# One chain of indirect adds onto the output in a routed expert layer, with token numbers found in another order

**Profile.** One profiled execution on the slowest core, in us unless ns is written; L12 is line 12 of the kernel. 1 busy time (PEld: TensorE's weight loads), 2 busy tenths in 40 slices (PEclk: granted clock), 3 DMA queues, 4 the chain that ended last, 5 costly groups with the idle time before them and its releaser, 6 DMA issues.

```text
span 320.9 us, 6480 instructions
## 1 busy us (share of the span) xinstructions
PE 253.4 (79%) x2120; PEld 200.3 (62%) x2120; DVE 224.9 (70%) x689; ACT 198.9 (62%) x581; POOL 159.9 (50%) x163
## 2 busy tenths in 40 slices
PE   1879999998673786679999999999999946449910
PEld 1546666666542564568888888888887823249910
DVE  4363788888948565788988989898886178794310
ACT  3036788888823354678888888888887525416700
POOL 0423234447905105567777667776774172063771
PEclk9995999999999798999999999999999987857975
DMA  7992000000200000000000000000000022011334
GB/s 242 412 431 94 3 3 0 2 2 2 68 0 0 2 0 0 0 3 1 2 2 0 3 1 2 2 0 2 2 3 0 3 66 69 2 36 28 33 33 74
DMA packets 7904, 13.07 MB, mean 41 GB/s; under 512 B 704, under 2 KB 6208, under 8 KB 7488
## 3 DMA queue, kind: packets, MB, share of 16 engines
q1 hardware_dynamic: 6320, 11.06, 9.3%
q0 software_dynamic: 1552, 1.61, 3.4%
HBM read 10.54 MB, written 2.65 MB: 41 GB/s over the span
## 4 chain that ended last, share of the span: by engine, by line
PE 59%; DVE 18%; issue 10%; ACT 4%; POOL 3%; DMA 3%; SPq 0%; POOLq 0%; ACTq 0%; DVEq 0%
PE high L538 6%; PE pair L506 6%; PE low L527 5%; PE high L496 5%; PE high L514 4%; PE high L342 3%; DVE neg_max L716 3%; PE high L639 3%; DVE hits L1020 3%; PE pair L331 2%; PE low L311 2%; PE low L473 2%; PE low L471 2%; PE low L472 2%; POOL head_rstd L1352 2%
## 5 line engine op out<-in xcount | busy, mean ns | idle before, releaser
L1352 POOL TENSOR_TENSOR head_rstd<-head_var,minus_half 128x8 f32<-128x8 f32 x32 | 52.4, 1637 | 15.9 <-DVE head_var L906 15.9
L1358 POOL TENSOR_TENSOR prob<-prob,rinv 128x512 f32<-128x512 f32 x32 | 33.3, 1040 | 26.9 <-DVE rinv L931 26.9
L1192 ACT ACTIVATE prob<-pair,neg_max 128x128 f32<-128x128 f32 x128 | 36.4, 374 | 2.7 <-DVE neg_max L895 2.6
L895 DVE TENSOR_REDUCE neg_max<-pair 128x4 f32<-128x512 f32 x32 | 22.1, 691 | 12.9 <-PE pair L506 12.3
L1094 ACT ACTIVATE prob<-pair,neg_max 128x128 f32<-128x128 f32 x88 | 25.1, 389 | 9.0 <-DVE neg_max L716 9.0
L496 PE MATMUL high<-const_sb,qkn 128*128 128x128 f32 x128 | 20.2, 281 | 7.9 <-DVE qkn L912 7.9
L1287 POOL TENSOR_TENSOR rope_a<-qk,const_sb 128x256 f32<-128x256 f32 x8 | 5.8, 729 | 39.6 <-DVE qk L701 39.6
L1324 POOL TENSOR_TENSOR rstd<-var_eps,minus_half 128x4 f32<-128x4 f32 (+1 forms) x5 | 5.7, 1138 | 37.4 <-DVE var_eps L762 29.8
L1184 ACT ACTIVATE qkT<-high,q_bias,q_gain 128x256 f32<-128x256 f32 x32 | 18.1, 564 | 8.8 <-DVE qkT L919 8.6
L506 PE MATMUL pair<-qkT 64*128 64x128 f32 x256 | 22.9, 297 | 0.4 <-ACT prob L1192 0.3
L925 DVE TENSOR_REDUCE rsum<-prob 128x4 f32<-128x512 f32 x32 | 21.7, 677 | 2.2 <-ACT prob L1192 2.2
(11 more groups left out here) (238 smaller groups left out, 725.4 us busy)
## 6 DMA issues: line engine op xcount, KB each, us to landing
fc1s_sb<-in_fc1s SPq DMA_DIRECT2D x1, 2048.0 KB, 14.4
fc2s_sb<-in_fc2s SPq DMA_DIRECT2D x1, 2048.0 KB, 18.5
wqk_sb<-in_wqk SPq DMA_DIRECT2D x1, 1024.0 KB, 8.1
tokens<-zx SPq DMA_DIRECT2D x1, 544.0 KB, 3.4
x_sb<-in_x SPq DMA_DIRECT2D x1, 512.0 KB, 4.2
fc_w_sb<-in_fc_w SPq DMA_DIRECT2D x2, 256.0 KB, 6.0
wv_sb<-in_wv SPq DMA_DIRECT2D x1, 512.0 KB, 8.9
wout_sb<-in_wout SPq DMA_DIRECT2D x1, 512.0 KB, 10.0
```

The costliest lines, as they stand in the source:

```text
L895: dve.tensor_reduce(neg_max[:, g, :].rearrange("p (a i) -> p a i", a=2), s1_pair, AX, ALU.max, negate=True).then_inc(max1_done, 1)
L1192: ex = act.activation(prob[:, g, (2 * i + a) * L:(2 * i + a + 1) * L], s1_ps[a][:, i * L:(i + 1) * L], ACT.Exp, bias=neg_max[:, g, 2 * a + ...
L1352: pool.tensor_tensor(head_rstd[:], head_var[:], minus_half[:], ALU.pow).then_inc(hrstd_done, 1)
L1358: pool.tensor_tensor(p, p, bc(rinv[:, g, :], [P, HG, L], 2), ALU.mult).then_inc(normed1, 1)
```

**Starting point.**

| what | value |
| --- | --- |
| time, median of 3 runs | 324.71 us (324.46 to 326.35) |
| time of the profiled execution | 322.74 us |
| its span | 320.9 us |
| mean granted TensorE clock over the span | 0.924 of full speed |
| TensorE matmul busy | 253.4 us (79%) |
| VectorE busy | 224.9 us (70%) |
| ScalarE busy | 198.9 us (62%) |
| GpSimd busy | 159.9 us (50%) |
| first gather begins | 282.70 us |
| first indirect add begins | 296.88 us |
| last indirect add begins | 310.83 us |
| join of `odd` onto `out` begins | 314.62 us |

**Computes.**

```python
tok = x.reshape(-1, d)                       # 1024 x 128
gate = softmax(tok @ Wgate.T)                # 1024 x 8
vals, idx = top_k(gate.T, 128)               # 8 x 128
idx_flat = idx.T.reshape(-1)
w = vals.T
g = _ln(tok[idx_flat], mlp_g, mlp_b).reshape(128, 8, d)
y = gelu(einsum('ked,ehd->keh', g, fc1s) + b1s)
y = (einsum('keh,edh->ked', y, fc2s) + b2s) * w[..., None]
tok = tok.at[idx_flat].add(y.reshape(-1, d))
```

**Change tried.** All eight adds go onto `out`, each waiting for the one before it. The scratch, its zero store and the join are gone. The last gather is issued after the first add. VectorE saves the last expert's token numbers after the first `yw`. TensorE runs matmuls on constants ahead of and between the first `find_ids`, their result unused, and interleaves the other `find_ids` and `rowsT` differently.

```diff
 @block.sync
-            sp.wait_ge(zero_set, 1)
-            sp.dma_start(t["odd"].rearrange("(t p) c -> p t c", p=P), bc(zero[:], [P, NT, C], 1)).then_inc(zero_stored, 16)
...
-            sp.wait_ge(zero_stored, 16)
             sp.wait_ge(x_stored, 16)
-            sp.wait_ge(s_out, 16)
+            sp.wait_ge(added, 16 * E)
 @block.tensor
+            def keep_busy(n):
+                for i in range(n):
+                    pe.matmul(bank[0][:, 0:2 * P], ones_b[:], same_b[:].rearrange("p a k -> p (a k)"), start=True, stop=True)
...
+            keep_busy(6)
             for e in range(NG):
                 find_ids(e)
+                if e + 1 < NG:
+                    keep_busy(5)
             pe.wait_ge(s_moe, 48)
             rowsT(0)
+            find_ids(NG)
+            rowsT(1)
             for e in range(E + 1):
-                if e + NG < E:
-                    find_ids(e + NG)
-                if e + 1 < E:
-                    rowsT(e + 1)
                 if e < E:
                     hidden_e(e)
+                if e + NG + 1 < E:
+                    find_ids(e + NG + 1)
+                if e + 2 < E:
+                    rowsT(e + 2)
                 if e > 0:
                     out_e(e - 1)
 @block.vector
-            save_ids(E - 1)
             for e in range(E):
...
                 dve.scalar_tensor_tensor(yw[:, e, :], ...).then_inc(yw_done, 1)
+                if e == 0:
+                    save_ids(E - 1)
 @block.gpsimd
-            pool.memset(zero[:], 0.0).then_inc(zero_set, 1)
...
-            for e in range(E):
+            def fetch(e):
                 pool.wait_ge(ids_done, e + 1)
                 pool.indirect_dma_start(xg[:, e, :], None, token_rows, ...).then_inc(gathered[e], 16)
+            def add_back(e):
+                pool.wait_ge(yw_done, e + 1)
+                wait(pool, added, 16 * e)
+                pool.indirect_dma_start(out_rows, ..., yw[:, e, :], None, compute_op=ALU.add).then_inc(added, 16)
+            for e in range(E - 1):
+                fetch(e)
             pool.wait_ge(x_stored, 16)
-            pool.wait_ge(zero_stored, 16)
-            for e in range(E):
-                pool.wait_ge(yw_done, e + 1)
-                wait(pool, added[e % 2], 16 * (e // 2))
-                pool.indirect_dma_start(sums[e % 2], ..., yw[:, e, :], None, compute_op=ALU.add).then_inc(added[e % 2], 16)
-            for odd in range(2):
-                pool.wait_ge(added[odd], 16 * (E // 2))
-            pool.dma_start(sums[0], sums[1], accum_op=ALU.add, max_dma_last_dim=4096).then_inc(s_out, 16)
+            add_back(0)
+            fetch(E - 1)
+            for e in range(1, E):
+                add_back(e)
```

More of the change, by code:

```diff
@@ L167, in program @@
         iota_b, same_b = sb("iota_b", [P], BF16), sb("same_b", [2, P], BF16)
-        prior_b, ids_b, zero = sb("prior_b", [2, B * E], BF16), sb("ids_b", [B, 2], BF16), sb("zero", [C])
+        prior_b, ids_b = sb("prior_b", [2, B * E], BF16), sb("ids_b", [B, 2], BF16)
         with ExitStack() as whole:
@@ L193, in program @@
         xg = sb("xg", [E, ROW])
-        token_rows, sums = t["tokens"], (t["out"].rearrange("b t c -> (b t) c"), t["odd"])
+        token_rows, out_rows = t["tokens"], t["out"].rearrange("b t c -> (b t) c")
         xgT = sb("xgT", [2, CAP])
@@ L229, in program @@
         slots_ready, slots_done, s_done, cast_done = sem("slots_ready"), sem("slots_done"), sem("s_done"), sem("cast_done")
-        zx_done, zero_set, rows_stored, x_stored, zero_stored = sem("zx_done"), sem("zero_set"), sem("rows_stored"), sem("x_stored"), sem("zero_stored")
+        zx_done, rows_stored, x_stored = sem("zx_done"), sem("rows_stored"), sem("x_stored")
         ids_ready, ids_done, xgT_ready, xgT_done = sem("ids_ready"), sem("ids_done"), sem("xgT_ready"), sem("xgT_done")
-        gathered, added = [sem(f"gathered{e}") for e in range(E)], [sem("added_even"), sem("added_odd")]
+        gathered, added = [sem(f"gathered{e}") for e in range(E)], sem("added")
         hidE_ready, hidE_done, y_ready, yw_done = sem("hidE_ready"), sem("hidE_done"), sem("y_ready"), sem("yw_done")
@@ L238, in program @@
         s_const, s_qkv_w, s_rows, offsets_done = sem("const_loaded"), sem("qkv_w_loaded"), sem("rows_loaded"), sem("offsets_done")
-        s_out = sem("out_stored")
         qkv_ps, z_ps, kT_ps = bank[0][:, 0:3 * C], bank[0][:, 3 * C:], bank[0][:, 0:L]
@@ L608, in _ @@
                 mm.then_inc(totalled, 1)
-                for i in range(6):
-                    pe.matmul(bank[0][:, 0:2 * P], ones_b[:], same_b[:].rearrange("p a k -> p (a k)"), start=True, stop=True)
+                keep_busy(6)
             pe.wait_ge(masksT_done, 2)
@@ L1373, in _ @@
             pool.wait_ge(rows_stored, 16)
-            for e in range(E):
+            def fetch(e):
                 pool.wait_ge(ids_done, e + 1)
                 pool.indirect_dma_start(xg[:, e, :], None, token_rows, bass.IndirectOffsetOnAxis(ids[:, e:e + 1], 0)).then_inc(gathered[e], 16)
-            pool.wait_ge(x_stored, 16)
-            pool.wait_ge(zero_stored, 16)
-            for e in range(E):
-                pool.wait_ge(yw_done, e + 1)
-                wait(pool, added[e % 2], 16 * (e // 2))
-                pool.indirect_dma_start(sums[e % 2], bass.IndirectOffsetOnAxis(ids[:, e:e + 1], 0), yw[:, e, :], None, compute_op=ALU.add).then_inc(added[e % 2], 16)
-            for odd in range(2):
-                pool.wait_ge(added[odd], 16 * (E // 2))
-            pool.dma_start(sums[0], sums[1], accum_op=ALU.add, max_dma_last_dim=4096).then_inc(s_out, 16)
+            def add_back(e):
+                pool.wait_ge(yw_done, e + 1)
+                wait(pool, added, 16 * e)
+                pool.indirect_dma_start(out_rows, bass.IndirectOffsetOnAxis(ids[:, e:e + 1], 0), yw[:, e, :], None, compute_op=ALU.add).then_inc(added, 16)
+            for e in range(E - 1):
+                fetch(e)
+            pool.wait_ge(x_stored, 16)
+            add_back(0)
+            fetch(E - 1)
+            for e in range(1, E):
+                add_back(e)
 def constants():
@@ L1465 @@
     t["tokens"] = nc.dram_tensor("tokens", (B * L, C + E), F32, kind="Internal").ap()
-    t["odd"] = nc.dram_tensor("odd", (B * L, C), F32, kind="Internal").ap()
     program(nc, t)
```

**Forecast.** The prediction took GpSimd's queue of indirect adds to set the end: 292.5 + 7 x 3.7 + 3.2 + 1.0 = 322.6 against a span of 320.9, 1.7 us longer, so 326.4 us, range 324.0 to 328.4.

**Effect.** Change in run time: +2.3%.

| kernel | time, median | span of the profiled execution |
| --- | --- | --- |
| before | 325.53 us (324.46 to 326.52, 4 runs) | 320.9 us |
| changed | 332.38 us (331.56 to 333.18, 4 runs) | 330.8 us |

The ratio is 1.0227, with a 95% interval of 1.0184 to 1.027 (the two medians alone give 1.021): the change makes the kernel slower, by 1.8 to 2.7%.

The account below looks back on a forecast made before the run.

Parts of the forecast that it names:

- What is removed: At the kernel's end: the join goes, 6.3 us from 314.62 to the end; the zero store lies far ahead of it.
- The step of the chain: GpSimd's eight adds in one dependent chain: 3.7 us from add to add, with bounds of 3.5 and 4.0 us.
- The first add: Start of GpSimd's adds: at 292.5 us, 4.4 us earlier, after the last masks, seventh numbers, a gather's issue and two gaps.
- The end: After the last add starts: 3.2 us for it to land and about 1.0 us of closing.
- The experts' work is hidden: Earlier experts' work ahead of the adds: hidden, since results need only stay ahead of 3.7 us steps.
- The strongest other way out: In the add chain: an add alone in flight releases the next in 3.2 us, giving 322.9 us; no chance of its own.

**Why the prediction was wrong.**

The prediction was 326.4 us, 0.5% slower, in a range of 324.0 to 328.4; the kernel took 332.38 us, 2.1% more than the kernel before (325.53 us). The direction was right, the size was not, and slower by over 1% had been given 0.23.

**The main cause.** One chain of eight indirect adds replaces two alternating ones, and a chain lets only one add be in flight: the next one waits until it has landed. An add then costs its whole way, 4.09 us, where before two adds shared 4.02 us. With the single chain put into the kernel before and nothing else changed, the time rose from 325.84 to 334.62 us (ratio 1.0284, 1.021 to 1.0358). With the two chains and the join put back into the changed kernel it was 324.97 us, 7.4 less. The join that the chain saves costs 6.3 us once; the seven steps of the chain cost 28.6 us against 13.95 from first to last add before, 14.7 more. The head start of 3.7 us for the first add and the missing join do not make up for that.

**What is removed: right.** The join took 6.3 us from its start at 314.62 to the end, as counted. The zero store was taken to lie far ahead of the end and to be worth nothing; with the store alone put back into the changed kernel it took 332.27 us, which shows no difference.

**The step of the chain: the step that failed.** The prediction bounded it by 3.5 us (landing and a short gap) and 4.0 us (what a chain took before) and took 3.7. It measured 4.09. The trace before had the answer. The chain on the output stepped in 4.02 us while adds of the other chain ran between; GpSimd was idle 0.56 us ahead of such an add and only 0.33 ahead of the other, so the first was held by its own chain, not by the engine, which would have been ready after 2 x (1.55 + 0.30) = 3.7 us. The landings show it too: each add of both chains starts 0.73 to 0.80 us after the landing of the one before it on its own tensor, the same delay as in a single chain. So taking the other chain away could free nothing. To put the step below 4.0 us was to assume that the two chains slowed each other. With the chain alone put into the kernel before, the step is 4.06 us: 3.2 to 3.3 to land, 0.05 until the wait is released, 0.71 until the next add starts. The 3.79 us between the last add and the join misled me because the join is another kind of DMA: it started 0.53 us after the release, where an indirect add takes 0.71. Seven steps of 0.39 us are 2.7 us. This alone takes the forecast to 329.1 us, outside its range; its upper bound of 4.0 us for the step was also too low.

**The first add: right in kind, too early.** It was forecast 4.4 us earlier, set by the last masks, the seventh numbers, a gather's issue and two gaps of 0.3 us. Measured from the first gather it came 3.7 us earlier (10.5 against 14.2 us). The first result waited for TensorE and not for the masks: VectorE had finished masks, numbers and the weighted bias by 296.11 and stood 0.65 us until `out_e` was done at about 296.7. The first `yw` was then done at 297.11, just as the seventh gather's issue ended, and the add started 0.86 us after it, where the forecast had put a gap of 0.3. Together this is some 0.7 us of the sum. For the first matmuls of the first expert the constant matmuls bought nothing. The busy time by stage of the changed kernel, and then of the kernel before, shows it:

```profile
285.00:289.00 4.00, 2.94 (x39) 2.00 (x39) 4.00 (x26) 0.00 (x0) 1.25 (x2) 0.88 0.01 2
289.00:293.00 4.00, 2.93 (x26) 2.21 (x25) 4.00 (x27) 0.92 (x2) 3.09 (x4) 0.50 0.20 52
```

```profile
281.00:285.00 4.00, 1.12 (x24) 0.87 (x24) 4.00 (x27) 0.00 (x0) 2.00 (x2) 0.50 0.07 19
285.00:289.00 4.00, 2.95 (x26) 2.62 (x27) 4.00 (x25) 0.92 (x2) 3.08 (x4) 0.50 0.20 52
```

The granted clock is 0.88 while the token numbers are found, where the kernel before had 0.50 at the same stage (281 to 285 us), but it is back at 0.50 when the first expert begins, as it was in the kernel before from 285 to 289 us. The first eight matmuls of the first expert take 1.92 us in the changed kernel and 1.91 before:

```profile
291.82 1.92 PE L639 MATMUL high<-xgT,fc1s_sb 128*128 128x128 f32 x8
```

```profile
287.06 1.91 PE L639 MATMUL high<-xgT,fc1s_sb 128*128 128x128 f32 x8
```

The last eight matmuls behind the first result took 1.06 us, against 1.77 before, so there the clock was up. Whether that comes from the constant matmuls or from the new order no run separates.

**The end: right.** From the last add to the end of the span it was 330.8 - 326.59 = 4.2 us, as in the sum.

**The experts' work is hidden: right.** The last `yw` is done at 310.0 us, when only three of the eight adds have started.

**The strongest other way out, a next add 3.2 us after the one before:** no trace shows it; the shortest step in the changed kernel is 3.96 us, and even with half of the rows the step was 3.73.

Together the last stage grew by 5.15 us and not by 1.7: 2.7 from the step and 0.7 from the first add. That would have made 329.9 us out of the 324.71 that the forecast started from. Of the other 2.5 us, 1.1 are that starting value, as the kernel before has a median of 325.84 us over 13 later runs. The remaining 1.4 us lie ahead of the experts or in the spread between executions. Taking from each kernel's median time what its trace shows from first gather to end leaves

| kernel | median us | first gather to end us | left us |
| --- | --- | --- | --- |
| before | 325.84 | 38.2 | 287.6 |
| changed | 332.38 | 43.35 | 289.0 |
| chain alone | 334.62 | 46.2 | 288.4 |
| chains put back | 324.97 | 36.8 | 288.2 |
| zero store put back | 332.27 | 43.8 | 288.5 |

The last column differs by 1.4 us at most, with one trace for each, and the kernels with and without the store stand 0.5 us apart. The profiled execution of the kernel before is the odd one, with 322.74 - 38.2 = 284.5. So the 4.75 us by which the first gather is later in the changed kernel's trace are mostly that one execution's higher clock, which was luck. Whether the changed program loses a further 1 us or so there is left open.

**What to carry to other kernels.**

A chain of dependent indirect adds is a chain of round trips: count its step from start to start of one chain, as the trace shows it, and not from landing to landing with a guessed gap. Halving the rows of an add saved only a tenth of its step, so trimming rows gains little. A second chain with a join at the end won here by 7.4 us with eight adds; against a join of 6.3 us, paid once, it needs enough adds. Fewer and larger adds were not tried. Before comparing two traces place by place, compare them over the stages that the change cannot reach: a difference there is noise between executions and is not to be put down to the change.

**What the hardware showed that was not expected.**

- An indirect add of 128 rows of 512 bytes takes 4.06 to 4.09 us from start to start in a chain; with 64 rows 3.73 us. The Trainium skill, "DMA: Bandwidth & Descriptors", section "Anatomy of one DMA — SWDGE (gpsimd) path", says that a DMA has a fixed part that does not scale with size, dominated by the wait until the last write is confirmed. The two sizes here agree that most is fixed, at 2.9 and 3.3 us from issue to landing; what the fixed part consists of no run here shows. By that section's fit of 2.0 us and bytes over 436 GB/s an estimate for 64 KB is 2.15 us. The trace has 3.3 us for such an add, so the measurement decides.
- After a wait on a DMA is released, an indirect add starts 0.71 us later; the plain DMA of the join started 0.53 us later, and a gather whose token numbers had just been saved by VectorE 0.27 us later (289.42 to 289.69 in the kernel before). The first gather, though, started 0.90 us after its numbers (281.80 to 282.70), and the first add of the changed kernel 0.86 us after its `yw` (297.11 to 297.97). What sets these apart is open.
- The same stage of the same code, 100 to 120 us, ran at a mean granted clock of 0.91 in one execution and 0.66 in another, and from 120 to 140 us at 0.91 and 0.83; the first gather moved from 282.70 to 286.29 us with it.
